# Another order for the first body of each attention, and for the draining, on TensorE, ScalarE and VectorE

**Profile.** The page is one execution under the profiler, slowest core; times in us unless marked ns, Lnnn a source line. Parts: engine busy times, 40 slices in busy tenths (PEclk is TensorE's granted clock), DMA queues, the critical chain, the costliest instruction groups (busy, mean ns, idle before and its releaser), DMA issues.

```text
span 2231.3 us, 44541 instructions
## 1 busy us (share of the span) xinstructions
PE 2142.0 (96%) x11548; PEld 1814.4 (81%) x11548; DVE 1585.0 (71%) x3415; ACT 1370.0 (61%) x3561; POOL 1248.0 (56%) x1643
## 2 busy tenths in 40 slices
PE   8978999999999999999899979999999999999998
PEld 7956888888888888888778958888888888888877
DVE  7646777776777667777777647777777777777777
ACT  6544666666666666666655446666666666666654
POOL 5324666676666666666554345555555555555543
PEclk9999999999999999999999989999999999999999
DMA  4024343333444444344424133333333333333331
GB/s 160 19 73 134 134 142 113 111 109 121 137 142 137 133 142 142 133 152 148 137 88 135 30 112 113 112 115 112 112 112 112 112 112 112 112 113 114 108 96 76
DMA packets 217104, 258.01 MB, mean 116 GB/s; under 512 B 145616, under 2 KB 174416, under 8 KB 214992
## 3 DMA queue, kind: packets, MB, share of 16 engines
q1 hardware_dynamic: 212432, 244.64, 35.3%
q10 hardware_dynamic: 4608, 12.58, 1.7%
HBM read 127.14 MB, written 79.69 MB: 93 GB/s over the span
## 4 chain that ended last, share of the span: by engine, by line
PE 62%; DMA 12%; POOL 8%; DVE 5%; issue 5%; ACT 4%; SPq 3%; POOLq 0%; ACTq 0%; DVEq 0%
PE ps L861 48%; DMA stage<-in_wo 8%; PE ps L940 4%; PE ps L1224 3%; PE ps L1168 2%; DMA arena<-arena 2%; SPq L756 1%; ACT stage L1695 1%; ACT arena L1386 1%; DVE xacc L2226 1%; DVE arena L1879 1%; POOL arena L2517 1%; PE ps L887 1%; PE ps L875 1%; POOL stage L2518 1%
## 5 line engine op out<-in xcount | busy, mean ns | idle before, releaser
L2226 DVE TENSOR_TENSOR xacc<-ps,xacc 128x512 f32<-128x512 f32 x896 | 602.6, 686 | 196.9 <-PE ps L861 183.1
L1879 DVE TENSOR_TENSOR arena<-ps,arena 128x512 fp32r<-128x512 f32 (+4 forms) x744 | 424.9, 576 | 250.4 <-ACT arena L1386 250.3
L861 PE MATMUL ps<-arena,extra 128*128 128x512 f32 x1920 | 523.0, 402 | 8.5 <-DVE xacc L2226 8.5
L1686 ACT ACTIVATE stage<-ps,negmax 128x128 f32<-128x128 f32 (+6 forms) x512 | 260.4, 509 | 339.9 <-DVE negmax L2205 333.3
L861 PE MATMUL ps<-zT,arena 128*128 128x512 f32 (+1 forms) x1746 | 450.3, 403 | 10.3 <-ACT stage L1386 7.0
L1386 ACT ACTIVATE arena<-ps 128x512 fp32r<-128x512 f32 (+4 forms) x744 | 369.1, 506 | 141.5 <-PE ps L861 60.5
L861 PEld LDWEIGHTS ps<-arena,extra 128*128 128x128 f32 x1920 | 342.6, 189 | 90.9 <-DVE xacc L2226 17.1
L861 PEld LDWEIGHTS ps<-zT,arena 128*128 128x128 f32 x1746 | 319.9, 191 | 80.1 <-ACT stage L1386 10.6
L2530 POOL TENSOR_TENSOR extra<-extra_plain,extra 128x256 fp32r<-128x256 f32 (+1 forms) x256 | 223.3, 875 | 198.6 <-ACT extra L1386 197.9
L861 PE MATMUL ps<-arena 128*128 128x512 f32 x960 | 264.2, 412 | 11.4 <-POOL arena L2530 5.2
L1695 ACT ACTIVATE stage<-stage,rrec 128x128 f32<-128x128 f32 (+6 forms) x512 | 237.6, 533 | 54.3 <-DVE rrec L2211 54.3
(11 more groups left out here) (129 smaller groups left out, 3127.2 us busy)
## 6 DMA issues: line engine op xcount, KB each, us to landing
kept_b<-arena SPq DMA_DIRECT2D x16, 3584.0 KB, 11.0
arena<-kept_b SPq DMA_DIRECT2D x112, 512.0 KB, 6.1
arena<-arena SPq DMA_DIRECT2D x128, 128.0 KB, 3.0
stage<-in_wo SPq DMA_DIRECT2D x16, 1024.0 KB, 13.0
stage<-stage SPq DMA_DIRECT2D x248, 64.0 KB, 2.0
extra<-arena SPq DMA_DIRECT2D x120, 128.0 KB, 3.0
kept_q<-arena SPq DMA_DIRECT2D x16, 768.0 KB, 4.1
arena<-kept_q ACTq DMA_DIRECT2D x32, 384.0 KB, 6.3
```

The costliest lines, as they stand in the source:

```text
L861: last = nc.tensor.matmul(dst, w, m, start=start and n == 0, stop=stop and n == len(passes) - 1, skip_group_check=skip)
L1686: nc.scalar.activation(prob[u][:, poff(u, i):poff(u, i) + w], bank_s(i)[:, 0:w], ACT.Exp, bias=negmax[:, k % 2, i:i + 1], accum_out=rowsum ...
L1879: return nc.vector.tensor_tensor(dst, src, part.bitcast(F32), ALU.subtract)
L2226: nc.vector.tensor_tensor(xs, bank_y(k, j), xs, ALU.add).then_inc(y_added, 1)
```

**Timings so far.**

- profiled execution: 2233.13 us, span 2231.3 us
- TensorE busy: 2142.0 us (96%)
- VectorE busy: 1585.0 us (71%)
- ScalarE busy: 1370.0 us (61%)
- GpSimd busy: 1248.0 us (56%)

**Task.**

```python
x = x + 0.5 * ffn(layernorm(x))
x = x + attn(layernorm(x))
x = x + 0.5 * ffn(layernorm(x))
# attn: 32 heads
q = rms_norm(x @ wq_a.T, q_norm_w) @ wq_b.T            # 384 -> 32 x (128 + 64)
q_nope, q_pe = split(q); q_pe = rope(q_pe)
kv_c, k_pe = split(x @ wkv_a.T); k_pe = rope(k_pe)     # 128 + 64
k_nope, v = split(rms_norm(kv_c, kv_norm_w) @ wkv_b.T) # 32 x (128 + 128)
scores = (q_nope @ k_nope.T + q_pe @ k_pe.T) * scale   # causal
out = softmax(scores) @ v
return out @ wo.T
# ffn: 8 experts of rank 16, two of them per token
w = top2_gates(softmax(x @ router_w.T + router_b))
return ((x @ A.T) * w) @ Bm.T * 0.5
```

**Modification.** The orders of `first_body` are split into one for p = 0 and one for p = 1 on three engines, and orders within them move. In short: on TensorE `q2` goes before `values` of slot 0; for p = 0 `values` of slot 1 goes from before the scores of slot 2 to after them, with `score(2, 0)` before the fill `m0`, and `outputs(2, 1)` and that `values` now stand between `pe0` and `w0`; for p = 1 `values` of slot 1 goes from behind the outputs to behind `score(2, 2)`. On ScalarE the operations of `split_a` (which wait for GpSimd) go behind the transposes' copies, and for p = 0 `pe0` is copied before the normalising of slot 2. On the SyncE queue the first body loads the weights of group 1 before it stores the combined weight of group 0. In `drained` a few outputs change place. The lists of VectorE follow those of TensorE. The bodies in the loops keep their orders, except that `keep_b` is cut in two functions called one after the other.

```diff
@@ SyncE, first_body
                 if p == 0:
+                    split_b(0)
+                    load_wo(1)
                     keep_b(0)
-                    load_wo(1)
                     kept(0)
@@ TensorE, first_body
-                fills("pf1")
+                fills("pf1", "q2")
                 values(slot_n(p, 0, 0), 0, True)
-                fills("q2")
                 turn(1, 0)
                 turn(1, 1)
-                fills("m3")
-                turn(1, 2)
-                turn(1, 3)
-                fills("q3", "m2")
                 if p == 0:
-                    values(slot_n(p, 0, 1), 1, False)
+                    fills("m3", "q3")
+                    turn(1, 2)
+                    fills("m2")
+                    turn(1, 3)
+                    score(2, 0)
                     fills("m0")
-                    score(2, 0)
                     score(2, 1)
                     fills("m1")
                     score(2, 2)
+                    outputs(2, 0)
                     score(2, 3)
                     fills("pe0")
-                    outputs(2, 0, 1)
+                    outputs(2, 1)
+                    values(slot_n(p, 0, 1), 1, False)
                     fills("w0")
...
                 else:
+                    fills("q3")
+                    turn(1, 2)
+                    turn(1, 3)
                     score(2, 0)
                     score(2, 1)
                     fills("pe0")
                     score(2, 2)
+                    values(slot_n(p, 0, 1), 1, False)
                     outputs(2, 0, 1)
                     score(2, 3)
-                    outputs(2, 2, 3)
-                    outputs(2, 4, 5)
-                    values(slot_n(p, 0, 1), 1, False)
+                    outputs(2, 2, 3, 4, 5)
...
@@ TensorE, drained
-                out_(0, 0, 1)
                 turn_probs(n, 3, 2, False)
-                out_(0, 2, 3)
+                out_(0, 0, 1, 2, 3)
...
                 turn_ffn(s, 1)
+                out_(1, 0)
...
                 up(0)
-                out_(1, 0, 1)
+                out_(1, 1, 2, 3)
                 turn_ffn(s, 2)
-                out_(1, 2, 3)
@@ ScalarE, first_body, p == 0 (before, and after)
-                norms(p, 0, 1)
-                fills("q2")
-                turn(1, 0)
-                turn(1, 1)
-                fills("m3")
-                split_a(unit_n(p, 0, 2), 1)
-                turn(1, 2)
-                turn(1, 3)
-                split_a(unit_n(p, 0, 2), 2)
-                fills("q3", "m2", "m0")
+                    norms(p, 0, 1, 2, 3)
+                    split_a(unit_n(p, 0, 2), 0)
+                    fills("q2")
+                    norms(p, 0, 1, 3)
+                    fills("m3")
+                    turn(1, 0)
+                    turn(1, 1)
+                    fills("q3")
+                    turn(1, 2)
+                    fills("m2")
+                    turn(1, 3)
+                    apart(p, 0, 2, 0, 1)
+                    fills("m0")
                     split_b(0, B11, first=True)
+                    split_a(unit_n(p, 0, 2), 1)
...
                     exps(p, 0, 2, 3)
                     fills("pe0")
+                    norms(p, 0, 2)
@@ VectorE, first_body
-                tokens(n)
-                maxi(1, 1)
-                inverses(p, 0, 0)
+                if p == 0:
+                    maxi(1, 1)
+                    inverses(p, 0, 0)
+                    tokens(n)
+                else:
+                    inverses(p, 0, 0)
+                    tokens(n)
+                    maxi(1, 1)
```

More of the change, by code:

```diff
@@ L614, in keep_wq, with split_b @@
                              w_q.bitcast(F32)).then_inc(wq_kept, 16)
-            def keep_b(g):
+            def split_b(g):
                 sp.wait_ge(b_lo, 3 * g + 3)
@@ L621, in keep_b @@
                 settle(sp)
+            def keep_b(g):
                 sp.dma_start(kept_b[bass.ds(g, 1)].rearrange("a p n -> p (a n)"),
@@ L734, in body @@
                         landed_wqn(g + 1)
+                    split_b(g)
                     keep_b(g)
@@ L1100, in first_body @@
                     outputs(2, 4, 5)
-                else:
+                    score(3, 0)
+                    outputs(2, 6)
+                    score(3, 1)
+                    turn(2, 0)
+                    turn(2, 1)
+                    fills("q0")
+                    score(3, 2)
+                    turn(2, 2)
+                    outputs(3, 0, 1)
+                    score(3, 3)
+                    outputs(3, 2, 3)
+                    turn(2, 3)
+                    fills("q1")
+                    outputs(3, 4, 5)
+                    values(slot_n(p, 0, 2), 2, False)
+                    outputs(3, 6)
+                else:
+                    fills("q3")
+                    turn(1, 2)
+                    turn(1, 3)
                     score(2, 0)
@@ L1557, in first_body @@
                 exps(p, 0, 0, 1)
[L1558 to L1566, removed]
+                if p == 0:
+                    keep_latents(n)
+                    squares(n)
+                    exps(p, 0, 0, 2)
+                    exps(p, 0, 0, 3)
+                    read_fill(p, 0, "pe1", PRO[p])
+                    exps(p, 0, 1, 0)
+                    exps(p, 0, 1, 1)
+                    norms(p, 0, 0)
+                else:
+                    keep_latents(n)
+                    squares(n)
+                    read_fill(p, 0, "pe1", PRO[p])
+                    exps(p, 0, 0, 2)
+                    exps(p, 0, 0, 3)
+                    exps(p, 0, 1, 0)
+                    norms(p, 0, 0, 0, 3)
+                    exps(p, 0, 1, 1)
+                    norms(p, 0, 0, 3)
                 turn(0, 0)
@@ L1576, in first_body @@
                 exps(p, 0, 1, 3)
-                valued(slot_n(p, 0, 0))
-                norms(p, 0, 1)
-                fills("q2")
-                turn(1, 0)
-                turn(1, 1)
-                fills("m3")
-                split_a(unit_n(p, 0, 2), 1)
-                turn(1, 2)
-                turn(1, 3)
-                split_a(unit_n(p, 0, 2), 2)
-                fills("q3", "m2", "m0")
-                if p > 0:
-                    q_weights_back(1, 0)
-                    q_weights_back(1, 1)
-                if p == 0:
-                    split_b(0, B11, first=True)
[L1593 to L1597, removed]
+                norms(p, 0, 1, 0, 2)
+                if p == 0:
+                    valued(slot_n(p, 0, 0), whole=False)
+                    norms(p, 0, 1, 2, 3)
[11 more added lines that the diff above has]
+                    fills("m0")
+                    split_b(0, B11, first=True)
+                    split_a(unit_n(p, 0, 2), 1)
+                    exps(p, 0, 2, 0)
+                    apart(p, 0, 2, 1)
+                    split_a(unit_n(p, 0, 2), 2)
+                    fills("m1")
+                    exps(p, 0, 2, 1)
                     split_wpe(p, 1)
@@ L1611, in first_body @@
[L1611 to L1625, removed]
+                    fills("w0", "w1")
@@ new lines, in first_body @@
+                    valued(slot_n(p, 0, 1), y_n(p, 0, 2) + 6)
+                    exps(p, 0, 3, 0)
+                    turn(2, 0)
+                    exps(p, 0, 3, 1)
+                    turn(2, 1)
+                    split_a(unit_n(p, 0, 3), 1)
+                    fills("q0")
+                    split_a(unit_n(p, 0, 3), 2)
+                    turn(2, 2)
+                    exps(p, 0, 3, 2)
+                    exps(p, 0, 3, 3)
+                    turn(2, 3)
+                    norms(p, 0, 3)
@@ new lines, in first_body @@
+                    fills("q1")
+                    valued(slot_n(p, 0, 2))
+                else:
+                    fills("q2")
+                    valued(slot_n(p, 0, 0))
+                    norms(p, 0, 1, 2, 3)
+                    turn(1, 0)
+                    norms(p, 0, 1, 3)
+                    turn(1, 1)
+                    fills("q3")
+                    turn(1, 2)
+                    turn(1, 3)
+                    q_weights_back(1, 0)
+                    q_weights_back(1, 1)
+                    apart(p, 0, 2, 0, 1)
+                    exps(p, 0, 2, 0)
+                    split_a(unit_n(p, 0, 2), 1)
+                    apart(p, 0, 2, 1)
+                    fills("pe0")
+                    split_a(unit_n(p, 0, 2), 2)
+                    exps(p, 0, 2, 1)
+                    exps(p, 0, 2, 2)
+                    exps(p, 0, 2, 3)
+                    norms(p, 0, 2)
+                    valued(slot_n(p, 0, 1), y_n(p, 0, 2) + 6)
+                    exps(p, 0, 3, 0)
+                    turn(2, 0)
+                    exps(p, 0, 3, 1)
+                    turn(2, 1)
+                    fills("q0")
+                    split_a(unit_n(p, 0, 3), 1)
+                    turn(2, 2)
+                    split_a(unit_n(p, 0, 3), 2)
+                    exps(p, 0, 3, 2)
```

(53 more changed lines are left out.)

13 lines of the change are left out of this document (5 added, 8 removed).

**After the run.**

| kernel | median of its runs | range |
|---|---|---|
| before | 2230.51 us (4 runs) | 2229.45 to 2236.15 |
| changed | 2207.87 us (4 runs) | 2207.41 to 2209.18 |

A forecast was written before the change was run, and what follows sets the result against it. The prediction took TensorE as the bound, with gains only at the seams: 6 us (first body, p = 0) + 1 (p = 1) + 1 (draining) + 0 (queue) = 8 us, of which 7.5 kept: 2224 us, range 2217 to 2232.

The forecast's parts named there:

- the first half of the argument: Whole kernel: TensorE bounds it, busy 96% of the span; the change can only win idle time and lower clock at seams.
- The step that failed: Both first bodies: stacked transfers, landing at about 157.5 and 1316.6 us, hold slot 2's scores; about 2 and 1 us go.
- the first body of the second attention: First body of p = 1: TensorE's gain before the last stacked transfer is lost in the wait; about 1 us in all.
- its own terms, 2 + 2.8 + 2 us: First body of p = 0: long pause 2 us, wait before w0 filled 2.8 us, half clock 2 us; about 6 us.
- The draining: Draining of p = 0: a 0.5 us transpose fills the 2.20 us wait for GpSimd, an output a later gap; 1 us.
- The queue: SyncE queue, first body of p = 0: loading group 1's weights ahead of the big store gives 0 to 1 us.
- the half clock behind the pauses of the first attention: First body of p = 0: with fewer pauses, some 2 us of half clock come back.
- The fallback into "slower" at 2239 us: First body: score(2, 0) and split_a make a new ScalarE or VectorE wait, half clock 10 us longer; slower's chance 0.09.

The follow-up runs named there:

- two variants of the changed kernel: Changed kernel, second attention's seven loads behind the first stacked transfer, or also behind the swap: 2211.61 and 2209.58 us; with store first 2210.34 and 2206.10 us.

**Why the prediction was wrong.**

The change won 23 us (2230.51 to 2207.87 us) where 7.5 were predicted. The direction was right, and so was the first half of the argument: TensorE bounds the kernel, the loops don't change, and the two long pauses (6.1 us in the first body of the first attention, 9.2 us in that of the second) were ScalarE standing at an operation that waits for GpSimd, with the copies for TensorE queued behind it.

**The main cause.** The order of ScalarE's list. With only two operations of each first body moved on ScalarE, the high-part copies that wait for GpSimd's sums, to behind the transposes' copies and behind the first exponentials of the next slot, the kernel before took 2215.5 us: 15.4 us less by its ratio, of the 23 us, with TensorE's and VectorE's lists untouched. Put back into the changed kernel, the same two operations cost 4.7 us by the ratios (7.4 us by the medians), and pauses of 5.1 and 10.5 us came back. The two numbers differ because the new order of TensorE has other work for the same pauses; the causes overlap and don't simply add. Of the rest, the draining has some 3 to 4 us; the remaining 4 to 5 us, of the new orders of TensorE and VectorE and of the smaller moves on ScalarE, were not taken apart.

Behind the main cause stands one that the change left alone. In the second attention of the kernel before, the inputs of the sum that ScalarE waited for were there at 1298.1 us, but GpSimd started it at 1312.2 us, because the second rotation stands ahead of it in GpSimd's list and waited 10.6 us for a transfer. It is the same fault one engine further on, and with ScalarE out of the way TensorE still waits 2.6 us for GpSimd there. No run put the sum ahead of the rotation, so what that is worth isn't known.

**The step that failed.** The prediction said that the next scores behind the long pause need the transfers of the second rotation, which would land at about 157.5 us in the first attention and at 1316.6 us in the second, so that most of the pause would stay. That was a wrong reading of which transfers these scores wait for. They wait for the first set of stacked transfers, which holds the columns that slot 2 reads; the second set is asked for by slot 3 only. The changed kernel's trace shows it: these scores start at 151.74 us and the second set is issued at 154.30 us; in the second attention it is 1290.39 and 1299.06 us. With ScalarE's two operations moved alone it is 152.64 and 152.88 us in the first attention. In the trace before, the transfer stood next to the end of the pause in both attentions, and nearness in time was taken for dependence. The semaphore count in the kernel's own wait would have told: it asks for 64 times the number of the first rotation, and for 64 more only before slot 3.

Its price: the first body of the second attention was given 1 us and won 8.9 us by itself (2224.09 us with only that part changed, interval 5.6 to 12.3 us). That of the first attention with its queue order was given 6 to 7 us (its own terms, 2 + 2.8 + 2 us, are 6.8 us without the queue) and won 9.2 us (2223.23 us with only that part changed); its interval, 5.8 to 12.3 us, still holds the forecast. But that near hit is in part luck: by the marks the first body itself won 15.1 us, and the group behind it gave 4.9 us back, and neither was in the sum.

**The draining.** It was given 1 us, for a transpose that fills a pause of 2.2 us and an output that fills another. It is worth 4.2 us alone (interval 2.5 to 6.3 us), and 2 to 4.5 us when taken out of the changed kernel; in the traces the stretch around it is 2.8 us shorter on average with the new order. By the times all of it comes from the output that moves ahead of the next stage's first product (4.9 us alone); the transposes alone gave 0.9 us with an interval that holds zero. The prediction counted only what fits into a pause. Why one output of this size gives more than its own length stays open. The clock of the stretch was 0.93 of full before and 0.98 with the output moved, but 1.00 with the transposes moved, which gained nothing.

**The queue.** Loading the next weights ahead of the big store was given 0 to 1 us of gain. It seems to cost: with the store first the changed kernel took 2204.2 and 2206.0 us in two comparisons, against 2207.9 and 2208.0 us, and two variants of the changed kernel were 1.3 and 3.5 us faster with the store first. Each interval overlaps with that of its partner, but the sign is the same four times. The store then lets the queue go on after 11.6 us instead of 16.1 us, and the swap that feeds GpSimd in the next group stands behind its end; in the traces this takes away one pause of 2.1 us and makes another longer by 1.1 us. The first half of group 1 took 31.4 us before, 36.3 and 34.8 us in the changed kernel, and still 33.5 and 33.6 us with the store first. So the order of the queue is a part of what group 1 gives back, not all: with TensorE early, TensorE waits there for the end of the store or for the weights behind it. The prediction hadn't asked what would bind in the group behind.

**The clock.** Two microseconds were given to the half clock behind the pauses of the first attention. Before, the stretches from 155 to 160 and from 170 to 175 us ran at 0.50 and 0.52; now one does, from 160 to 165 us, after 5 us in which TensorE was busy for 1.9 us. One of the two went, as guessed; the size alone can't be split off by these runs.

The fallback into "slower" at 2239 us didn't happen: no new wait of that size came up on ScalarE or VectorE.

The Trainium skill, in Perfetto Trace Analysis, section Optimization Strategy, tells the reader to find the gaps on the limiting engine and the semaphore and the instruction that end them, and perhaps to check the source for the dataflow. The trace agrees here, with an addition: the 9.2 us pause had ScalarE's copy as its releaser, and what mattered was that this copy had stood ready behind an 11.4 us wait for GpSimd that wasn't its own.

**What to carry to other kernels.**

An engine that works off a written list is as late as the first wait in it. When TensorE pauses for a copy on a half-idle engine, look at what stood ahead of that copy: if it waits for a slower engine and its own reader comes later, move it behind everything that is ready, past the next stage's first operations too and not only past the nearest copies. Before a nearby transfer is named as the bound, read the semaphore's count in the wait; and when a stage gets 15 us shorter, ask which long transfer sets the start of the next one. Then ask the same of the engine that was waited for: here GpSimd's sum stood ready behind a rotation. On a shared queue, look at what stands ahead of a small transfer that starts a chain, but count who is behind the big ones then: here moving seven loads back took one wait away and made another, and won nothing.

**What the runs showed of the hardware.**

A small transfer behind big ones on the same queue takes their time. The swap of the second rotation (four transfers of 32 KB; such transfers land 1.9 us after issue in the median) took 9.0 to 10.0 us to land when seven loads of 512 KB were issued just ahead of it, though nothing in the data ties them. The stacked transfers of 64 KB landed after 7.8 us in the median behind the same seven loads in the kernel before, and after 2.2 us without them. The Trainium skill, in DMA: Bandwidth & Descriptors, section Queues, rings and completion order, says that on each DMA engine the descriptors of a queue are consumed in ring order; these traces agree, with 9.5 us against 1.9 us in the median.

Executions differ in parts that no change touches: the first score of the first attention came at 124.34 us in the trace before, at 125.93 us in that of the changed kernel and at 127.37 us in a second trace of the same changed kernel. A gain of 2 us can't be read from one pair of traces.

The clock fell here without one long pause. In the first body of the first attention it was at half, 1.2 GHz, in the stretch from 160 to 165 us, behind 5 us with pauses of 1.6, 0.4 and 1.3 us. A second trace of the same kernel has the same pauses within 0.2 us, and half clock in the same stretch. But a pause doesn't always bring it: behind the 2.1 us pause in group 1 the clock was 0.71 over 5 us in the one trace and 1.00 in the other.
